# Gate and up projections of eight chunks as seven block products instead of eight

**Trace summary.** One profiled execution on the slowest core, in us unless ns is written; L12 is line 12 of the kernel. 1 busy time (PEld: TensorE's weight loads), 2 busy tenths in 40 slices (PEclk: granted clock), 3 DMA queues, 4 the chain that ended last, 5 costly groups with the idle time before them and its releaser, 6 DMA issues.

```text
span 325.1 us, 4231 instructions
## 1 busy us (share of the span) xinstructions
PE 317.3 (98%) x1413; PEld 256.2 (79%) x1413; DVE 171.9 (53%) x346; ACT 139.2 (43%) x239; POOL 5.4 (2%) x15
## 2 busy tenths in 40 slices
PE   5998999999999999999999999999999999999995
PEld 3776888888888888888888888888887878778784
DVE  1588765543344556574544454443785475542444
ACT  4568754554335757273444455232535240310100
POOL 1500000000000000000000000000000000000000
PEclk9999999999999999999999999999999999999999
DMA  6964362223378222334333220000005000000303
GB/s 181 327 201 139 105 195 62 92 75 103 105 252 316 52 89 74 107 102 107 105 105 98 68 75 0 0 2 0 0 0 196 1 0 2 0 1 0 131 0 129
DMA packets 13439, 29.22 MB, mean 90 GB/s; under 512 B 2898, under 2 KB 5330, under 8 KB 13042
## 3 DMA queue, kind: packets, MB, share of 16 engines
q1 hardware_dynamic: 12866, 27.37, 26.8%
q0 software_dynamic: 560, 1.68, 1.5%
HBM read 26.95 MB, written 2.10 MB: 89 GB/s over the span
## 4 chain that ended last, share of the span: by engine, by line
PE 93%; ACT 3%; DMA 2%; DVE 2%; issue 0%; SPq 0%; DVEq 0%
PE bank L660 27%; PE bank L661 26%; PE bank L662 26%; PE bank L698 3%; DMA XF<-in_x 2%; PE bank L712 1%; PE bank L711 1%; PE bank L821 1%; PE bank L822 1%; PE bank L774 1%; PE bank L776 1%; DVE XF L652 1%; PE bank L778 1%; ACT BGU L282 1%; PE bank L736 1%; PE bank L737 1%
## 5 line engine op out<-in xcount | busy, mean ns | idle before, releaser
L660 PE MATMUL bank<-PH,GUH 128*128 128x512 f32 x168 | 65.4, 389 | 0.0
L661 PE MATMUL bank<-PL,GUH 128*128 128x512 f32 x168 | 65.4, 389 | 0.0
L662 PE MATMUL bank<-PH,GUL 128*128 128x512 f32 x168 | 65.4, 389 | 0.0
L512 DVE TENSOR_TENSOR act_f<-sil,bank 128x512 f32<-128x512 f32 x22 | 15.1, 687 | 43.8 <-ACT sil L341 43.7
L660 PEld LDWEIGHTS bank<-PH,GUH 128*128 128x128 f32 x168 | 31.5, 188 | 6.7
L662 PEld LDWEIGHTS bank<-PH,GUL 128*128 128x128 f32 x168 | 31.5, 188 | 6.5
L661 PEld LDWEIGHTS bank<-PL,GUH 128*128 128x128 f32 x168 | 31.5, 188 | 6.5
L660 PE MATMUL bank<-ACH,WDH 128*128 128x512 f32 x88 | 34.7, 394 | 0.3 <-ACT sil L341 0.3
L662 PE MATMUL bank<-ACH,WDL 128*128 128x512 f32 x88 | 34.4, 391 | 0.0
L661 PE MATMUL bank<-ACL,WDH 128*128 128x512 f32 x88 | 34.3, 389 | 0.0
L341 ACT ACTIVATE sil<-bank 128x512 f32<-128x512 f32 x22 | 13.1, 596 | 47.5 <-PE bank L698 47.4
(11 more groups left out here) (135 smaller groups left out, 507.3 us busy)
## 6 DMA issues: line engine op xcount, KB each, us to landing
w_raw<-in_w_ffn SPq DMA_DIRECT2D x21, 512.0 KB, 4.0
w_raw<-in_w_ffn SPq DMA_DIRECT2D x22, 256.0 KB, 2.6
l_raw<-in_l_w SPq DMA_DIRECT2D x2, 1536.0 KB, 9.0
out_t<-XF SPq DMA_DIRECT2D x8, 256.0 KB, 2.1
b_raw<-in_b_gu SPq DMA_DIRECT2D x88, 16.0 KB, 2.7
sel_raw<-in_a_sel SPq DMA_DIRECT2D x8, 152.0 KB, 5.4
XF<-in_x SPq DMA_DIRECT2D x4, 256.0 KB, 5.8
XF<-in_x POOLq DMA_DIRECT2D x4, 256.0 KB, 6.5
```

The source lines that it names most:

```text
L512: nc.vector.tensor_tensor(act_f[par][:, :], sil[par][:, :], up_bank(s)[:, :], ALU.mult).then_inc(act_done, 1)
L660: nc.tensor.matmul(bank, wh, mh, start=start, stop=False)
L661: nc.tensor.matmul(bank, wh, ml, start=False, stop=False)
L662: return nc.tensor.matmul(bank, wl, mh, start=False, stop=stop)
```

**Starting point.**

- Time, median of 3 (lowest to highest): 326.06 us (325.91 to 326.28)
- Profiled execution: its time, its span: 326.88 us, 325.1 us
- PE busy: 317.3 us (98%), 1,413 matmuls
- DVE busy: 171.9 us (53%), 346 instructions
- ACT busy: 139.2 us (43%), 239 instructions
- DMA: 29.22 MB, mean 90 GB/s
- Chain that ended last: PE 93%, ACT 3%, DMA 2%, DVE 2%

**Computes.**

```python
def lora_add(base, inp, A, B):
    Ab = A[layer_idx][lora_indices]
    Bb = B[layer_idx][lora_indices]
    t = jnp.einsum('bri,bni->bnr', Ab, inp)
    return base + jnp.einsum('bor,bnr->bno', Bb, t) * SCALE
gate = lora_add(jnp.einsum('bnh,fh->bnf', x, W_gate), x, A_gate, B_gate)   # f = 1376
up = lora_add(jnp.einsum('bnh,fh->bnf', x, W_up), x, A_up, B_up)
act = jax.nn.silu(gate) * up
down = lora_add(jnp.einsum('bnf,hf->bnh', act, W_down), act, A_down, B_down)
...
x = x + int8_linear(down) + bias          # 512 x 512
x = x + _L1_ffn_ref(_L1_cond_ref(x, ...), ...)   # each 512 x 512 with top-2 routed LoRA
```

**Change tried.** For chunks 3 to 10 the gate and up weights of the chunk are a matrix of 2 by 2 blocks (up and gate by the two halves of the input features, each block 128 by 256), and the input is 2 by 2 blocks too (halves of the input features by halves of the tokens). The block product is made in Strassen's way (the variant with 15 additions): seven block products of 6 matmuls, both token halves in one pass. The sums of inputs are made and split once (`sum_t`, `split_t`), the sums of weights once a chunk (`sum_w`, `split_s`). Products collect in three PSUM banks X, Y and Z; X is copied to SBUF three times a chunk by ACT, and DVE adds the copies. Chunks 0 to 2 stay plain, each for both halves. Down of the first token half runs inside the pass, and all of down of the second half (11 items of 14 matmuls) after it. The loops of the engines are unrolled, buffers get fixed places, gate and up weights are loaded once, and the warm-up has 14 matmuls for 9.

```diff
-WARMUP = 9
+WARMUP = 14
+PLAIN = 3
+A11, A12, A22, S3, S1, S2, S4 = range(7)
...
 # ACT (high) in the pass
+            for c in range(PLAIN, FC):
+                more = c + 1 < FC
+                if c > PLAIN:
+                    split_act0(c - 1)
+                silu(c - 1, 1)
+                take_p1(c)
+                if c > PLAIN:
+                    split_wd(c - 1)
+                if more:
+                    split_w(c + 1)
...
+                silu(c, 0)
+                take_u2(c)
+                if more:
+                    split_b(c + 1)
...
+                take_u3(c)
...
+                if more:
+                    split_s(c + 1)
...
 # DVE: the new sums
+            def sum_w(c):
...
+                nc.vector.tensor_tensor(w_sum[:, 0:2, :], w_raw[:, 0:1, :].to_broadcast([P, 2, QT]), w_raw[:, 1:4:2, :], ALU.subtract).then_inc(s_part, 1)
+                dve.wait_ge(s_part, 2 * i + 1)
+                nc.vector.tensor_tensor(w_sum[:, 2, :], w_raw[:, 1, :], w_sum[:, 1, :], ALU.subtract).then_inc(s_part, 1)
+                dve.wait_ge(s_part, 2 * i + 2)
+                nc.vector.tensor_tensor(w_sum[:, 3, :], w_raw[:, 2, :], w_sum[:, 2, :], ALU.subtract).then_inc(s_sum, 1)
+            def sum_c11(c):
...
+                nc.vector.tensor_tensor(snap1[:, :], Y[:, :], snap1[:, :], ALU.add).then_inc(c11_done, 1)
+            def add_u4(c):
...
+                nc.vector.tensor_tensor(snap2[:, :], Z[:, :], snap2[:, :], ALU.add).then_inc(u4_done, 1)
+            def sum_c12(c):
...
+                nc.vector.tensor_tensor(snap2[:, :], Y[:, :], snap2[:, :], ALU.add).then_inc(c12_done, 1)
+            def act_0(c):
...
+                nc.vector.tensor_tensor(act0[c % 3][:, :], sil[0][:, :], X[:, :], ALU.mult).then_inc(act_done[0], 1)
+            def up_1(c):
...
+                nc.vector.tensor_tensor(act1[:, c, :], Z[:, :], snap3[:, :], ALU.add).then_inc(u1_done, 1)
+            def act_1(c):
...
+                nc.vector.tensor_tensor(act1[:, c, :], sil[1][:, :], act1[:, c, :], ALU.mult).then_inc(act_done[1], 1)
...
 # DVE in the pass
+            for c in range(PLAIN, FC):
+                more = c + 1 < FC
+                if c > PLAIN:
+                    split_act0(c - 1)
+                    sum_c12(c - 1)
+                else:
+                    act_plain(2, 1)
+                if more:
+                    sum_w(c + 1)
+                if c > PLAIN:
+                    act_1(c - 1)
+                if c > PLAIN:
+                    split_wd(c - 1)
+                if more:
+                    split_w(c + 1)
...
+                sum_c11(c)
+                add_u4(c)
+                if more:
+                    split_b(c + 1)
...
+                if more:
+                    split_s(c + 1)
...
+                act_0(c)
+                up_1(c)
...
 # PE in the pass
+            for c in range(PLAIN, FC):
+                i = c - PLAIN
+                items = range(PLAIN) if i == 0 else (c - 1,)
+                pe.wait_ge(w_lo, c + 1)
+                pe.wait_ge(act_done[0], c)
+                block_product(X, c, A11, *of_x(0, 0), True).then_inc(p1_done, 1)
+                pe.wait_ge(s_lo, c + 1)
...
+                block_product(Z, c, S1, *of_t(T1), True)
+                pe.wait_ge(s1_done, i + 1)
...
+                block_product(Y, c, A12, *of_x(2, 0), True)
+                pe.wait_ge(b_lo, c + 1)
+                lora(Y, c, 0, 0).then_inc(gate_done[0], 1)
...
+                block_product(X, c, S2, *of_t(T2), False).then_inc(u2_done, 1)
+                n = items[0]
+                ready(n)
+                down_a(n)
...
+                down_o(n, 0)
+                pe.wait_ge(s2_done, i + 1)
...
+                block_product(X, c, S3, *of_t(T3), False).then_inc(u3_done, 1)
+                down_main(n, range(1, KD)).then_inc(dn_done, 1)
...
+                pe.wait_ge(s3_done, i + 1)
...
+                block_product(X, c, A22, *of_t(T4), False)
+                lora(X, c, 0, 1).then_inc(up0_done, 1)
+                pe.wait_ge(u4_done, i + 1)
+                lora(Z, c, 1, 1).then_inc(z_done, 1)
+                pe.wait_ge(c11_done, i + 1)
+                block_product(Y, c, S4, *of_x(2, 1), True)
+                lora(Y, c, 1, 0).then_inc(gate_done[1], 1)
```

More of the change, by code:

```diff
@@ L77, in build, with at @@
[L77 to L88, removed]
+        def at(name, kb, shape, dt=F32):
+            return nc.alloc_sbuf_tensor_at(name, shape, dt, offset=int(kb * KB))
@@ new lines, in ring @@
+        def ring(name, kb, n, shape, dt, step):
+            return [at(f"{name}{i}", kb + i * step, shape, dt) for i in range(n)]
+        cst = at("cst", 2.5, [P, CONSTS])
+        SEL = at("SEL", 3.5, [P, P], F32R)
+        lang_bias = at("lang_bias", 4, [P, B, E])
+        rt_raw = at("rt_raw", 4.25, [P, 2, KD, E])
+        ids_sb = at("ids_sb", 4.5, [1, 8], I32)
+        lang_i = at("lang_i", 4.53125, [P, B], I32)
+        lang_f = at("lang_f", 4.5625, [P, B])
+        warm = at("warm", 4.59375, [P, 1])
@@ new lines, in build @@
+        part_l = at("part_l", 4.625, [P, HS, E])
+        logit = at("logit", 4.75, [P, HS, E])
+        top8 = at("top8", 4.875, [P, HS, E])
+        top8_i = at("top8_i", 5, [P, HS, E], U32)
+        top2_f = at("top2_f", 5.125, [P, HS, 2])
+        gap = at("gap", 5.15625, [P, HS, 1])
+        gap_e = at("gap_e", 5.1875, [P, HS, 1])
+        half_sum = at("half_sum", 5.21875, [P, HS, 1])
+        gate2 = at("gate2", 5.25, [P, HS, 2])
+        onehot = at("onehot", 5.28125, [P, HS, 2, E])
+        chosen = at("chosen", 5.53125, [P, HS, 2, E])
@@ L120, in build @@
[L120 to L130, removed]
@@ L156, in build @@
+        TGU = (PB[3], PB[2])
         ROUTE, HID, GATET, LOGITS = PB[4:8]
[L158 to L161, removed]
@@ L186, in f32, with raw_of, rt, wd_slot @@
             return ap.bitcast(F32)
[L188 to L200, removed]
-                    k = h * FC + first + j
-                    step(i * 2 + (first + j), i * 2 + k, k % 2, i + k // 2)
-        def one_step(h, c, step):
-            s = h * FC + c
-            step(c, s, s % 2, s // 2)
+        def raw_of(c):
+            return w_sum if c == 1 else w_raw
+        def rt(i, k, n=RC, first=0):
+            return RT[:, (i * KD + k) * P + first:(i * KD + k) * P + first + n]
+        def wd_slot(n):
+            return n % 2 if n < FC else (n - FC + 2) % 4
+        def ffn_bank(t):
+            return (5, 6, 7, 4, 0, 1, 2, 3)[t]
         block = ctx.enter_context(nc.Block())
@@ L245, in _ @@
+            load_a(0)
+            load_a(1)
+            load_b(0)
+            load_w(2)
+            load_b(1)
+            for b in range(B):
+                sp.dma_start(ad_raw[:, b, :, :], a_dn[bass.DynSlice(who[b], 1)].rearrange("a p n -> p (a n)")).then_inc(ad_in, 16)
+            load_b(2)
+            load_wd(0)
+            load_wd(1)
+            load_w(3)
+            load_b(3)
+            load_wd(2)
+            load_b(4)
+            load_w(4)
             for b in range(B):
                 sp.dma_start(bd_raw[RANK * (b % HS):RANK * (b % HS) + RANK, b // HS, :],
-                             b_dn[dyn(who[b])].rearrange("a r n -> r (a n)")).then_inc(bd_in, 16)
@@ L248, in _ @@
-            steps(sp, 0, load(0), first=4, turns=LOOPED - 1)
-            one_step(0, FC - 1, load(0))
+                             b_dn[bass.DynSlice(who[b], 1)].rearrange("a r n -> r (a n)")).then_inc(bd_in, 16)
+            sp.dma_start(rt_raw[:, :, :, :], routers[:, :, :, :]).then_inc(rt_in, 16)
+            for c in range(5, FC):
+                load_wd(c - 2)
+                load_b(c)
+                load_w(c)
+            for n in range(FC - 2, FC + 3):
+                load_wd(n)
+            sp.wait_ge(gate_done[1], FC)
@@ new lines, in split_bd, with split_rt @@
+            def split_bd():
+                act.wait_ge(bd_in, 16 * B)
+                high(BD1[0:64, :, :], bd_raw[:, :, :])
+                high(BD1[64:128, :, :], bd_raw[:, :, :])
+                high(BD2[0:64, :, :], bd_raw[:, :, :]).then_inc(bd_hi, 1)
+            def split_rt(i):
+                act.wait_ge(rt_in, 16)
+                act.wait_ge(rt_zero, 1)
+                for k in range(KD):
+                    last = high(rt(i, k, E), rt_raw[:, i, k, :])
+                last.then_inc(rt_hi, 1)
@@ new lines, in _ @@
+            act.wait_ge(w0_in[0], 16)
+            high(WSH[0][:, A11, :], w_raw[:, 1, :]).then_inc(w0_hi, 1)
+            split_x(0)
+            high(WSH[0][:, A21, :], w_raw[:, 0, :]).then_inc(s_hi, 1)
+            split_x(1)
+            act.wait_ge(w0_in[1], 16)
+            high(WSH[0][:, A12:A22 + 1, :], w_raw[:, 2:4, :]).then_inc(w_hi, 1)
+            split_x(2)
+            split_x(3)
+            split_w(1)
+            split_a(0)
+            split_x(4)
+            split_x(5)
+            split_a(1)
@@ new lines, in _ @@
+            split_b(0)
+            rhs_gu(0)
+            split_b(1)
```

(241 more changed lines are left out.)

870 lines of the change are left out of this document (431 added, 439 removed).

**Estimate beforehand.** TensorE was taken to bound the kernel. From 326.1 us: minus 11 for removed matmuls, plus 5 stall, plus 3 start waits, minus 2.5 warm-up gave 320.6; leaning slightly lower, 320 us was forecast, range 314.5 to 326.

**Effect.** About level: a run takes 0.4% less time than it did.

The kernel took 324.78 us, median of 20 runs (323.94 to 325.66), against 325.9 us before (325.41 to 327.44, 20 runs). The ratio is 0.996, 95% interval 0.9949 to 0.997: faster by 1.1 us, where 11 us of matmuls had been taken away.

A forecast was written before the change was run, and what follows sets the result against it.

The forecast's parts named there:

- waits at the start: Before the pass: VectorE has about 40 us of splits, input sums and masks, as much as TensorE's matmuls; 3 us lost.
- longer warm-up: At the kernel's start: 14 warm-up matmuls close the 2.06 us gap, after which matmuls ran slow; returns some 2.5 us.
- stall in the pass: Each pass chunk: VectorE and ScalarE's 8.7 us queue plus 0.5 us handovers exceeds 8.65 us of matmuls; 5 us in all.
- The strongest case for slower: In the pass: VectorE's queue with handovers takes 16 us a chunk, not 13.7; kernel ends at 331 us; slower 0.10.
- The worth of the product left out: In the pass: 48 matmuls removed, six in each of eight chunks, at 0.23 us each; 11 us saved, all on the path.

**Why the prediction was right in direction and wrong in size.**

The forecast was 320 us, 6 us faster; the kernel took 324.78 us, 1.1 us faster than 325.9 us. The time lies inside the range of 314.5 to 326 us, near its slow end.

**The main cause.** The change takes 48 of 1,413 matmuls off a path that is bound by TensorE, and that is worth 10.9 us; nearly all of it is lost again because TensorE waits. Ahead of the pass it waits by the order of the work: TensorE's own order puts LoRA products, whose operands are not ready before 30.05 us, ahead of 36 matmuls that could run, and VectorE's order makes the LoRA operands of the second token half late. With the same instructions in another order there, and one load asked for earlier to suit it, the kernel took 316.25 us, 8.5 us less. With TensorE's order changed and only two input tiles split earlier for it, it took 324.54 us, no less. Inside the pass TensorE waits once, for the split of the down-LoRA weights; with that also moved from chunk 6 to chunk 3 the kernel took 313.84 us, another 2.4 us less. The sum of 10.9 us equals the worth of the missing matmuls by chance: the new order takes 8.5 us off a start that the change had made only 5.8 us worse.

**What failed.** The forecast added 3 us of waits at the start, took off 2.5 us for a longer warm-up, added 5 us of stall in the pass, and had no term for the down-LoRA split. Start and warm-up together were put at 0.5 us and cost 5.8 us, the split cost 2.3 us, and the stall was nil. It was luck that the error of 5 us in the stall went the other way: without that term, and with the rest as it was, the sum would have been 315.6 us and not 320.6. The strongest case for slower, 16 us a chunk and 331 us in all, did not come about: a chunk took 13.75 us.

**The worth of the product left out** was forecast as 48 x 0.23 = 11 us from the distance of matmul starts and not from their 0.39 us of duration (which would have said 18.7 us). This held: with an eighth product of six matmuls put back in each chunk the kernel took 335.74 us, 10.96 us more.

**The stall in the pass** was forecast at 0.6 us a chunk, 5 us in all, because VectorE's and ScalarE's queue looked 0.5 us longer than TensorE's matmuls. This step failed. A chunk takes 13.75 us, and its matmuls are 13.70 us, so the stall is nil. The forecast had 8.7 us of work and 0.5 us of handovers between the LoRA of X and the end of X's second copy to SBUF, against 8.65 us of matmuls. The trace shows 8.15 us in all (91.95 to 100.10 us), and TensorE needed the copy at 100.43. About half of the difference is that the term took the duration of each VectorE instruction as its cost, the very error that it had avoided for TensorE: VectorE's instructions behind one another start 0.60 us apart while each shows 0.69 us (91.95, 92.55; 93.34, 93.95, 94.55). Not all do, as those that use the result of the one before start 0.7 us behind a 0.68 us one (94.55, 95.26), and the twelve operations of the queue, 7.5 us by their durations, took 7.0. The rest is that ScalarE's two instructions overlap too (98.99, 99.52) and that the handovers between the engines took next to nothing (98.95 to 98.99 us). The timelines of VectorE and ScalarE in the changed kernel:

```profile
93.34 0.69 DVE L595 TENSOR_TENSOR A0L<-act,A0H 128x512 fp32r<-128x512 f32 x1
93.95 0.68 DVE L684 TENSOR_TENSOR snap<-bank,snap 128x512 f32<-128x512 f32 x1
94.55 0.68 DVE L619 TENSOR_TENSOR w_sum<-w_raw 128x512 f32<-128x512 f32 x1
95.26 0.43 DVE L621 TENSOR_TENSOR w_sum<-w_raw,w_sum 128x256 f32<-128x256 f32 x1
...
98.27 0.68 DVE L675 TENSOR_TENSOR snap<-bank,snap 128x512 f32<-128x512 f32 x1
```

```profile
98.99 0.63 ACT L374 ACTIVATE sil<-snap 128x512 f32<-128x512 f32 x1 [1.80 <-DVE snap L675]
99.52 0.58 ACT L322 ACTIVATE snap<-bank 128x512 f32<-128x512 f32 x1
```

**The start** was forecast to lose 3 us to waits, with the reason that VectorE has as much work there as TensorE. The side was right and the size and the reason were wrong. Up to the pass the matmuls are 41.1 us and end at 59.65 us, so 18.5 us are lost, where the kernel before lost 12.7 us in all; that is 5.8 us more. It is not VectorE's total: with the same work in another order the pass began at 51.1 us. In the changed kernel TensorE waited 3.0 us for the first LoRA weights, which ScalarE could begin to split only at 15.77 us, when their transfer had come, and 2.3 us for the LoRA weights of chunk 1, split by ScalarE and VectorE one behind another until 30.0 us; a stretch of slow matmuls came behind each. It had 36 matmuls for that time, but behind those products in its own order. With them moved ahead, it stood 7.7 us at the next place: the LoRA operands of the second token half stood in VectorE's queue behind activations that waited for TensorE's LoRA products of the first half. Only both orders together gave 8.5 us. One thing that the forecast did not price is that a chunk's LoRA weights are now split for both token halves at once, in instructions of 1,059 ns on ScalarE where the kernel before had 624 ns; what part that has in the 5.8 us was not tried.

**The longer warm-up** was forecast to return 2.5 us. It returned nothing: with 9 matmuls instead of 14 the kernel took 324.51 us. The first matmuls did run 0.23 us apart, but they only reached the next wait sooner, and the LoRA product of chunk 1 started at 30.05 us with 14 and at 29.97 us with 9; behind a wait of 3.0 us and behind one of 2.3 us there were matmuls 0.43 us apart again, with a granted clock of 0.63 and 0.58 in those stretches, so several came at 1.2 GHz. The Trainium skill, "TensorE: Matmul & The Clock Gate", section "What's actually happening", has the slow state as the default that activity releases; the distances here agree with its two clocks. So in this kernel the longer warm-up was worth nothing while these waits stood behind it; what it is worth in the new order, where the granted clock stays at 1.00 up to the pass, was not tried.

**What was not seen at all:** the split of the down-LoRA weights at chunk 6. Three copies of 1.06 us on ScalarE and one subtraction of 1.22 us on VectorE stood in front of the product that frees X. Two chunks earlier that product had ended at 92.64 us, 0.9 us before TensorE needed X at 93.54; here it started 2.5 us later than it could have, so TensorE was late by 1.7 us, and a few distances behind it were longer (0.31, 0.45, 0.34 us); moved to chunk 3, where three down items run and VectorE idled for 4.5 us, it was free, and the kernel took 322.47 us, 2.3 us less. The forecast had no term for it.

Summed over the stretch up to the int8 linear in the two profiled executions: 10.9 us gained, 5.8 us lost ahead of the pass, 2.3 us at chunk 6, 0.7 us in small pieces, 2.1 us left. The medians of 20 runs are closer, 1.1 us apart. The profiled execution of the kernel before was one of its longer ones (326.88 us against a median of 325.9), that of the changed kernel one of its shorter (324.24 against 324.78), so these books are good to 1.5 us. The spans of the single executions of the changed kernel vary from 322.2 to 323.9 us; what makes them vary was not tried.

**What to carry to other kernels.**

When work is taken off the bounding engine, look first at the stretch where that engine was already waiting, here the start: more than half of the gain (5.8 of 10.9 us) went into waits there, behind a busy share of 96%. Look at its own order first for work that could run while it waits, and then at what the next wait will be. Trace the queue of every feeding engine, the one that issues the loads included, for an instruction that waits on the bounding engine while something that engine needs stands behind it. Price every pipelined engine by the distance between starts, VectorE and ScalarE too, and put one-time work into the step with the most slack.

**What the runs showed of the hardware that was not expected.**

- A long matmul shows 0.39 us and costs 0.2275 us at full clock and 0.427 us at half. The Trainium skill, "TensorE: Matmul & The Clock Gate", section "Wait — 56ns, not 53.3ns?", gives 215.7 and 426.7 ns for 512 columns. The slow distance agrees; the fast one is 12 ns longer here, and the measurement decides.
- ScalarE's copies overlap a little as well: 128x512 ones start 0.52 us apart and show 0.62 us. The Trainium skill, "ScalarE: Activation LUTs", section "What ACT_TABLE_LOAD costs", has back-to-back instructions overlapping by about 93 ns; the trace agrees (0.10 us here).
- The granted clock of a window can read 1.00 over slow matmuls: in the kernel before, the window from 8 to 13 us has twelve matmuls, all but one of them 0.43 us apart, at a clock of 1.00. The distance between starts is the surer sign.
- Asking for eight small gathers of LoRA weights (64 KB each, each behind a load of its address into a register) kept SyncE's queue for 8.1 us, from 5.38 us on, and the eight of 16 KB behind them, which use the same registers, 4.3 us. The last of these was asked for by 17.90 us, and ScalarE, which waited for them, started at 19.26, while DMA was at a share of 0.37 in the window from 14 to 17 us. By this the asking set the time and not the bytes; no run changed it.
